# A new order of the calls inside one step of a decoder layer's software pipeline, on TensorE and ScalarE

## The chip, the cores and the metric

The kernel runs on one core of one Trainium2 chip. The metric is the device time of one execution in microseconds, the median over several runs; smaller is better. Engines are called TensorE (PE in the rows), VectorE (DVE), ScalarE (ACT), GpSimd (POOL) and SyncE (SP, which only issues transfers). Each has its own queue of instructions and they meet only through semaphores.

## The reference

A decoder layer on 2048 tokens of 128 features: causal linear attention with 16 heads of 8, a cross term with a context (a matrix of cosines), and a mixture of 8 experts of which each token takes 2. After each of the three a layernorm of the residual sum is taken.

```python
q, k, v = x @ Wq.T, x @ Wk.T, x @ Wv.T            # heads of 8
q, k = elu(q) + 1, elu(k) + 1
kv_cumsum = cumsum(einsum('blhd,blhe->blhde', k, v), axis=1)
k_cumsum = cumsum(k, axis=1)
out = einsum('blhd,blhde->blhe', q, kv_cumsum) / clip(einsum('blhd,blhd->blh', q, k_cumsum), 1e-6)
x = layernorm(x + out @ Wo.T)
v, t = x @ Wv.T + bv, ctx @ Wt.T + bt
x = layernorm(x + (v @ t.T) / max(|v| |t|, 1e-8))
gate = softmax(x @ gate_w); the two best experts of each token, their scores made to sum to 1
h = gelu(x @ w1[e] + b1[e]); y = h @ w2[e] + b2[e]
x = layernorm(x + weighted sum of the two y)
```

There are 16 sequences of 128 tokens, so one tile of 128 tokens is one sequence, and each cumulative sum is one product with a triangular matrix of ones (`upto`).

## The kernel before

The 16 tiles go through attention, cross term and gating in 8 pairs. This first phase is a software pipeline written out by hand: `pipeline` calls `step(n, ...)` for n = 0 to 7 on each engine, and in step n the attention of pair n, the output projection and first norm of pair n-1, the cross term and second norm of pair n-2, and the gating and scatter of pair n-3 run beside each other. Steps 0, 1, 2 and 7 are written out; 3 to 6 come from a loop of two steps. A tail then finishes the last pairs, and a second phase takes the scattered rows through the experts, 23 slots of 256 rows; a last short phase adds the two results of each token and norms them. Each engine's queue is in the order in which its own `step` calls its functions; there is no scheduler. A function waits for semaphores at its start, and what stands behind it in the same queue waits with it.

The calls that matter here, in the order of before. The names after the colon are the tiles by which the rows show them.

TensorE, `step`: `cum_k(n)`; `attend(n-1, 0)` (L633, transposes of `prod`); `turn_x2(n-3)` (L673, of `pay`); `turn_x1(n-2)` (L650, of x1); `cum_kv(n, 0)` (L625, one matmul of 512 columns; it waits until VectorE has written the outer products of the tile); `cross_v(n-2)` (L658); `gate(n-3)` (L682); `cum_kv(n, 1)`; `cross_dots(n-2)` (L663 and L664, four matmuls); `attend(n-1, 1)`; `project(n+1)` (L610, q, k and v of the next pair; it waits for the transposed input `xT_sb`); `out_proj(n-1)` (L642, it waits for ScalarE's `oT`); `positions(n-3)`; `cum_kv(n, 2)`; `cum_kv(n, 3)`. In step 1 alone, the context's inverse norms are turned into rows: `ctx_turn` (L593) ahead of the second `cum_kv`, then `ctx_row(0)` to `ctx_row(3)` (L599, four matmuls each) spread over the rest. `ctx_row(0)` waits for `itnT`, which ScalarE writes in `ctx_turned`.

ScalarE, `step`: `x2T_out`, `x1T_out`, `v_out` (copies of what TensorE has turned or projected; `v_out` writes vT and vsq, L920 and L921); `gate_exp`; `high_w1` of four experts in step 1 and of four in step 2 (L956, the float16 high part of w1: it depends on a load from long before, and VectorE's `split_w1` follows it); `cosine_scale` (L948, `wcos`, it waits for GpSimd's `ivn`); in step 1 `ctx_turned` (L883) and `ctx_row_out`; `oT_out` (L902); `qkv_out(n+1)` (L892 to L897: four passes over the output of `project`, of which e_qk is the exponential); `norm2` (L931), `norm1` (L909).

VectorE, `step` (not touched): `q_dot_sum`, `outer(n, 1)` (L1083), the attention's `weigh(n, 0)` and `weigh(n, 1)` (L1117, products with what `cum_kv` has summed) with the gating's `gate_top` between them, `cross_norm(n-2)` (L1159, vn, it waits for `cross_dots`), the rest of the gating, `split_w1`, `cosines` (L1163, it waits for `wcos`), `residual1(n-1)` (L1126, r, it waits for `out_proj`), statistics and moments, the row numbers, `weigh(n, 2)`, `shifts` (L1147, nmr, it waits for GpSimd's `rstd`), `weigh(n, 3)`, `outer(n+1, 0)`.

GpSimd, `step` (not touched): `ivn_of`, `residual2`, `features(n+1)` (L490, phi of the next pair, it waits for e_qk), `rstd_of` (L477 and L479), then four scatters. SyncE, `step` (not touched): `load_xT(n+1)` (L352), `load_x(n)`, a fill of scattered rows with zeros, and `keep_x2(n-2)` (L360), which waits for `norm2` of the same step; so the next `load_xT` goes out after it.

Of the kernel before, what the change touches and what calls it, by code (L numbers as in the profile page):

```python
# [39 lines left out]
def decoder_layer(nc, x, xT, ctxT, w_qkvT, w_oT, w_xvT, b_v, w_tT, b_t, gate_w, w1, b1T, w2, b2, out):  # L40
# [25 lines left out]
    with ExitStack() as ctx:  # L66
# [222 lines left out]
        def at(n, k):  # L289

            return isinstance(n, int) and n == k
# [31 lines left out]
        def at_least(eng, s, value):  # L323

            if not isinstance(value, int) or value > 0:
                eng.wait_ge(s, value)
# [248 lines left out]
        def _(pe):  # L575
# [8 lines left out]
            def ctx_norms():  # L584
                pe.wait_ge(tread, 2 * (T // 512))
                for b in range(TILES):
                    last = pe.matmul(GATE[:, b:b + 1], tsq[:, b * P:(b + 1) * P], ones[0:XH, 0:1], start=True, stop=True)
                last.then_inc(tnorm, 1)
# [6 lines left out]
            def ctx_row(c):  # L595
                pe.wait_ge(itnT_ok, 1)
                at_least(pe, itnrow_ok, c - 1)
                for b in range(4):
                    last = pe.matmul([DOT, GATE][c % 2][:, b * P:(b + 1) * P], pick[:, 4 * c + b, :], itnT[:, :],  # L599
                                     start=True, stop=True)  # L600
                last.then_inc(itnrow_ps, 1)

            def project(n, p, h):
                if at(n, 0):
                    pe.wait_ge(ld_wqkv, 16)
                pe.wait_ge(ld_xT[p], 16 * (h + 1))
                at_least(pe, qkv_read, 3 * n)
                at_least(pe, kcum_read, n)
                for t in range(2):
                    last = pe.matmul(QKV[:, t, 0:3 * P], xT_sb[p][:, t * P:(t + 1) * P], wqkv[:, :], start=True, stop=True)  # L610
                last.then_inc(qkv_ps, 1)

            def cum_k(n, p):
                if at(n, 0):
                    pe.wait_ge(consts, 9)
                pe.wait_ge(phi_ok, n + 1)
                pe.wait_ge(qkv_read, 3 * (n + 1))
                for t in range(2):
                    last = pe.matmul(QKV[:, t, 3 * P:4 * P], upto[:, :], phi[p][:, t, P:2 * P], start=True, stop=True)
                last.then_inc(kcum_ps, 1)  # L620

            def cum_kv(n, u):
                pe.wait_ge(kv_ok, 2 * n + u // 2 + 1)
                at_least(pe, prod_ok, 4 * n + u - 1)
                pe.matmul(CUM[u % 2][:, :], upto[:, :], kv[:, u // 2, (u % 2) * 512:(u % 2 + 1) * 512],  # L625
                          start=True, stop=True).then_inc(cum_ps, 1)

            def attend(m, t):

                pe.wait_ge(prod_ok, 4 * m + 2 * t + 2)  # L630
                at_least(pe, oT_ok, m)
                for d in range(HD):
                    last = pe.matmul(TR[:, t * P:(t + 1) * P], prod[:, t, d * P:(d + 1) * P], ident[:, :],  # L633
                                     start=(d == 0), stop=(d == HD - 1), is_transpose=True)
                last.then_inc(oT_ps, 1)
# [32 lines left out]
            def turn_x2(m, q):  # L668
                pe.wait_ge(x2_ok, 2 * (m + 1))
                pe.wait_ge(vT_ok, 2 * PAIRS if at(m, PAIRS - 2) or at(m, PAIRS - 1) else 2 * (m + 1))  # L670
                pe.wait_ge(y_read, min(m + 2, PAIRS - 1) if isinstance(m, int) else m + 2)
                for t in range(2):
                    last = pe.transpose(MM[:, t * P:(t + 1) * P], pay[q][:, t, 0, 0:P], ident[:, :])  # L673
                last.then_inc(x2T_ps, 1)

            def gate(m):
                pe.wait_ge(x2T_ok, m + 1)
                pe.wait_ge(pos_read, m + 1)
                if at(m, PAIRS - LEFT):
                    pe.wait_ge(cnt_read, 1)  # L680
                for t in range(2):
                    last = pe.matmul(GATE[:, t * EXPERTS:(t + 1) * EXPERTS], x2T[:, t * P:(t + 1) * P], gw[:, :],  # L682
                                     start=True, stop=True)
                last.then_inc(gate_ps, 1)
# [16 lines left out]
            def step(n, p, h, s0, s1, s2, s3, s4):  # L701
                if at(n, 1):
                    pe.wait_ge(ld_w, 16 * W_LOADS)
                if at(n, 2):
                    pe.wait_ge(itnrow_ok, 4)
                if s1:
                    cum_k(n, p)
                if s2:
                    attend(n - 1, 0)
                if s4:  # L710
                    turn_x2(n - 3, 1 - p)
                if s3:
                    turn_x1(n - 2, p)
                if s1:
                    cum_kv(n, 0)
                if s3:
                    cross_v(n - 2, s4)
                if s4:
                    gate(n - 3)
                if at(n, 1):  # L720
                    ctx_turn()
                if s1:
                    cum_kv(n, 1)
                if s3:
                    cross_dots(n - 2)
                if at(n, 1):
                    ctx_row(0)
                if s2:
                    attend(n - 1, 1)
                if at(n, 1):  # L730
                    ctx_row(1)
                if s0:
                    project(n + 1, 1 - p, h + p)
                if at(n, 0):
                    ctx_norms()
                if s2:
                    out_proj(n - 1)
                if s4:
                    positions(n - 3, 1 - p)
                if at(n, 1):  # L740
                    ctx_row(2)
                if s1:
                    cum_kv(n, 2)
                if at(n, 1):
                    ctx_row(3)
                if s1:
                    cum_kv(n, 3)

            project(0, 0, 0)
            ctx_project()  # L750
            pipeline(pe, step)


# [112 lines left out]
        def _(act):  # L866
# [19 lines left out]
                act.wait_ge(itnrow_ps, c + 1)  # L886
                act.activation(itn_row[:, c * 512:(c + 1) * 512], [DOT, GATE][c % 2][:, :], ACT.Copy).then_inc(itnrow_ok, 1)

            def qkv_out(n):
                act.wait_ge(qkv_ps, n + 1)  # L890
                at_least(act, phi_ok, n)
                act.activation(n_qk[:, :, :], QKV[:, :, 0:2 * P], ACT.Relu, scale=-1.0).then_inc(neg_ok, 1)  # L892
                act.activation(r_qk[:, :, :], QKV[:, :, 0:2 * P], ACT.Relu).then_inc(qkv_read, 1)
                act.wait_ge(neg_ok, n + 1)
                act.activation(e_qk[:, :, :], n_qk[:, :, :], ACT.Exp, scale=-1.0).then_inc(qkv_read, 1)
                at_least(act, kv_ok, 2 * n)
                act.activation(v_sb[:, :, :], QKV[:, :, 2 * P:3 * P], ACT.Copy).then_inc(qkv_read, 1)  # L897
# [19 lines left out]
            def v_out(m):  # L917
                act.wait_ge(vT_ps, m + 1)
                at_least(act, dot_ps, m)
                act.activation(vT[:, :], MM[0:XH, 0:2 * P], ACT.Identity, bias=bv[:, :]).then_inc(vT_ok, 1)  # L920
                act.activation(vsq[:, :], MM[0:XH, 0:2 * P], ACT.Square, bias=bv[:, :]).then_inc(vT_ok, 1)  # L921
# [17 lines left out]
            def gate_exp(m):  # L939
                act.wait_ge(gdif_ok, m + 1)  # L940
                at_least(act, w_ok, m)
                act.activation(share[:, :, 1], gdif[:, :], ACT.Exp).then_inc(gexp_ok, 1)
# [15 lines left out]
            def step(n, p, h, s0, s1, s2, s3, s4):  # L958
                if s4:
                    x2T_out(n - 3)  # L960
                if s3:
                    x1T_out(n - 2)
                    v_out(n - 2)
                if s4:
                    gate_exp(n - 3)
                if isinstance(n, int) and n in SPLIT_AT:
                    for e in SPLIT_AT[n]:
                        high_w1(e)
                if s3:
                    cosine_scale(n - 2)  # L970
                if at(n, 1):
                    ctx_turned()
                    ctx_row_out(0)
                if s2:
                    oT_out(n - 1)
                if at(n, 1):
                    ctx_row_out(1)
                if s0:
                    qkv_out(n + 1)
                if at(n, 1):  # L980
                    ctx_row_out(2)
                    ctx_row_out(3)
                if s3:
                    norm2(n - 2, p, h - 1, p)
                if s2:
                    norm1(n - 1, 1 - p)

            qkv_out(0)
            ctx_out()
            pipeline(act, step)  # L990

# [550 lines left out]
```

## Time and profile before

| what | value |
|---|---|
| median of 3 runs | 257.99 us (257.97 to 258.85) |
| the profiled execution's own time | 257.74 us |
| its span, first to last instruction | 255.9 us |
| busy: TensorE, its weight loads, VectorE, ScalarE, GpSimd | 198.3, 146.5, 146.4, 116.2, 130.3 us |
| mean granted TensorE clock | 0.938 of full speed |

The profiled execution took 1.84 us more than its span, and is 0.25 us under the median. Times in the rows are microseconds from the span's start. A float32 matmul of the program stands as two records in the trace (x2 is one call of `cum_kv`). The duration of a record holds its way through the array, which overlaps the next record; how fast TensorE goes on is read from one start to the next.

### The profile page before, as it was taken

Reading aid. Unit: us, or ns where it says so; the run is one execution under the profiler, and the core shown is the slowest. Engines: PE = TensorE matmul, PEld = TensorE weight load, DVE = VectorE, ACT = ScalarE, POOL = GpSimd, SP = SyncE. Lnnn points to the kernel's source line nnn. Section 1 sums busy time; section 2 is a strip of 40 time slices with the busy share of each in tenths; the row PEclk is TensorE's granted clock in tenths of the full one; section 3 lists DMA queues with packets and bytes.
Section 4 is the critical chain, followed back from the end, with each engine's and each line's share of the span. In section 5 each row is a group of like instructions: output and inputs, shape, how many; then the busy total and the mean of one; then the engine's idle time right before and its main releaser. Section 6 shows DMA issues by size and latency. Waiting matters only on the chain.

```text
span 255.9 us, 5402 instructions
## 1 busy us (share of the span) xinstructions
PE 198.3 (78%) x1314; PEld 146.5 (57%) x1315; DVE 146.4 (57%) x567; ACT 116.2 (45%) x281; POOL 130.3 (51%) x154
## 2 busy tenths in 40 slices
PE   2799999979697979796987699799999999920000
PEld 1237585636354545454755588789999999920000
DVE  0234787987978879796557663244433334322960
ACT  2456053844535353543752444545666655500171
POOL 8401301232758576664774675535555555570760
PEclk9997699999999999999999999999999999995555
DMA  6999929106080808070113222212222221116531
GB/s 179 329 314 323 330 73 317 38 28 204 23 250 10 255 8 251 14 230 1 62 35 87 81 75 84 85 42 85 86 73 84 83 79 59 40 51 190 154 106 51
DMA packets 31348, 31.17 MB, mean 122 GB/s; under 512 B 3216, under 2 KB 27792, under 8 KB 31232
## 3 DMA queue, kind: packets, MB, share of 16 engines
q1 hardware_dynamic: 26224, 23.66, 31.6%
q0 software_dynamic: 2528, 5.22, 5.8%
q10 hardware_dynamic: 2576, 2.06, 2.9%
q8 instruction: 9, 0.15, 0.3%
q14 instruction: 11, 0.09, 0.1%
HBM read 13.10 MB, written 16.78 MB: 117 GB/s over the span
## 4 chain that ended last, share of the span: by engine, by line
PE 38%; DVE 12%; POOL 11%; issue 9%; ACT 4%; DMA 2%; POOLq 1%; DVEq 1%; ACTq 0%
PE ps L827 15%; PE ps L811 4%; POOL x_rows L506 4%; PE ps L813 4%; PE ps L812 4%; POOL rstd L479 2%; PE ps L642 2%; PE ps L797 2%; PE ps L625 1%; ACT pay L931 1%; DMA y_in<-y_rows 1%; PE ps L633 1%; POOL rstd L572 1%; DVE st L1131 1%; POOL ivn L483 1%
## 5 line engine op out<-in xcount | busy, mean ns | idle before, releaser
L554 POOL DMA_INDIRECT y_rows<-prod,ridx x46 | 44.0, 957 | 33.8 <-DVE ridx L1426 26.2
L1021 ACT ACTIVATE g_sb<-ps,b_sb 128x256 f32<-128x256 f32 x92 | 36.0, 474 | 29.9 <-PE ps L813 29.9
L827 PE MATMUL ps<-w_sb,g_sb 128*128 x368 | 45.1, 276 | 0.0
L827 PEld LDWEIGHTS ps<-w_sb,g_sb 128*128 128x128 f32 x368 | 42.9, 192 | 0.7 <-issue 0.4
L506 POOL DMA_INDIRECT x_rows<-pay,rowi x32 | 35.3, 1102 | 11.6 <-issue 7.5
L1436 DVE TENSOR_TENSOR ysum<-ps,b_sb 128x256 f32<-128x256 f32 x23 | 9.8, 424 | 45.2 <-PE ps L827 45.2
L625 PE MATMUL ps<-kv,upto 128*128 128x512 f32 x64 | 34.6, 646 | 0.4 <-DVE kv L1083 0.4
L811 PE MATMUL ps<-xeT,w_hi 128*128 128x256 f16 x92 | 25.1, 273 | 3.9 <-DVE xeT L1420 1.5
L812 PE MATMUL ps<-xeT,w_hi 128*128 128x256 f16 x92 | 25.1, 273 | 0.0
L813 PE MATMUL ps<-xeT,w_lo 128*128 128x256 f16 x92 | 25.1, 273 | 0.0
L1117 DVE TENSOR_TENSOR prod<-qn,ps 128x512 f32<-128x512 f32 x32 | 21.6, 683 | 5.0 <-PE ps L625 3.8
L1083 DVE TENSOR_TENSOR kv<-phi,v_sb 128x1024 f32<-128x1024 f32 x16 | 19.5, 1217 | 0.1
L931 ACT ACTIVATE pay<-r,nmr,rstd 128x256 f32<-128x256 f32 x16 | 8.7, 594 | 23.5 <-DVE nmr L1147 23.5
L633 PE MATMUL ps<-ident,prod 128*128 128x128 f32 x128 | 17.7, 283 | 1.4 <-DVE prod L1117 1.4
L610 PE MATMUL ps<-wqkv,xT_sb 128*128 128x384 f32 x32 | 13.2, 539 | 4.9 <-DMA xT_sb<-xT_dram 4.9
L633 PEld LDWEIGHTS ps<-ident,prod 128*128 128x128 f32 x128 | 14.9, 146 | 3.0 <-DVE prod L1117 1.6
L483 POOL TENSOR_TENSOR ivn<-vn,half 128x2 f32<-128x2 f32 x8 | 6.1, 758 | 20.2 <-DVE vn L1159 20.1
L1043 ACT ACTIVATE itn_row<-w_raw,nmr,rstd 128x128 f32<-128x128 f32 x16 | 6.7, 482 | 19.9 <-DVE nmr L1479 19.9
L625 PEld LDWEIGHTS ps<-kv,upto 128*128 128x128 f32 x64 | 10.7, 198 | 6.0 <-issue 5.1
L811 PEld LDWEIGHTS ps<-xeT,w_hi 128*128 x92 | 9.0, 97 | 6.3 <-issue 5.4
L1014 ACT ACTIVATE xeT<-ps 128x256 f16<-128x256 f32 x23 | 8.8, 385 | 7.3 <-PE ps L797 7.3
L1442 DVE TENSOR_SCALAR prod<-ysum,wrow 128x128 f32<-128x128 f32 x46 | 11.1, 289 | 0.8
(159 smaller groups left out, 369.9 us busy)
## 6 DMA issues: line engine op xcount, KB each, us to landing
x_rows<-padding SPq DMA_DIRECT2D x9, 1040.0 KB, 6.8
kv<-x_rows SPq DMA_DIRECT2D x23, 130.0 KB, 2.1
w_raw<-w_dram SPq DMA_DIRECT2D x1, 2048.0 KB, 9.6
xT_sb<-xT_dram SPq DMA_DIRECT2D x8, 128.0 KB, 3.6
x_sb<-x_dram SPq DMA_DIRECT2D x8, 128.0 KB, 2.8
x_all<-pay SPq DMA_DIRECT2D x8, 128.0 KB, 2.2
x_rows<-padding SPq DMA_DIRECT2D x1, 910.0 KB, 5.2
ctx_sb<-ctxT_dram ACTq DMA_DIRECT2D x1, 768.0 KB, 6.5
```

The costliest lines, as they stand in the source:

```text
L506: pool.indirect_dma_start(x_rows, bass.IndirectOffsetOnAxis(ap=rowi[q][:, c:c + 1], axis=0), pay[q][:, c // TOP, c % TOP, :], None).then_i ...
L554: pool.indirect_dma_start(y_rows, bass.IndirectOffsetOnAxis(ap=ridx[r][:, t:t + 1], axis=0), y_sb[r][:, t, :], None).then_inc(returned[r], 16)
L610: last = pe.matmul(QKV[:, t, 0:3 * P], xT_sb[p][:, t * P:(t + 1) * P], wqkv[:, :], start=True, stop=True)
L625: pe.matmul(CUM[u % 2][:, :], upto[:, :], kv[:, u // 2, (u % 2) * 512:(u % 2 + 1) * 512], start=True, stop=True).then_inc(cum_ps, 1)
L633: last = pe.matmul(TR[:, t * P:(t + 1) * P], prod[:, t, d * P:(d + 1) * P], ident[:, :], start=(d == 0), stop=(d == HD - 1), is_transpose= ...
L811: pe.matmul(o, hi, xeT[r % 2][:, 0:ET], start=True, stop=False)
L812: pe.matmul(o, hi, xeT[r % 2][:, ET:2 * ET], start=False, stop=False)
L813: last = pe.matmul(o, w1_lo[:, bass.ds(e * FF + f * P, P)], xeT[r % 2][:, 0:ET], start=False, stop=True)
L827: last = pe.matmul(y_bank(j, r)[:, t * P:(t + 1) * P], g, w2_sb[:, bass.ds(e * FF + f * P, P)], start=(f == 0), stop=(f == FC - 1))
L1021: act.activation(g_sb[r % 2][:, f * ET:(f + 1) * ET], h_bank(j, r)[f], ACT.Gelu, bias=b1_sb[:, bass.ds(e * FC + f, 1)], scale=1.0 / W1_SCA ...
L1083: dve.tensor_tensor(o, k, v, ALU.mult).then_inc(kv_ok, 1)
L1117: dve.tensor_tensor(prod[:, t, half_u * 512:(half_u + 1) * 512].rearrange("p (d h e) -> p d h e", d=4, e=HD), q.broadcast_to([P, 4, HEADS, ...
```

## The change

In TensorE's `step`: `cum_kv(n, 0)` goes ahead of `turn_x2` and `turn_x1`; `cum_kv(n, 1)` goes to the place where `cum_kv(n, 0)` was, between `turn_x1` and `cross_v`; `project(n+1)` goes from behind `attend(n-1, 1)` to behind `gate`, ahead of `cross_dots` (and of `ctx_turn` in step 1); `cum_kv(n, 2)` goes ahead of `out_proj` and `positions` (in step 1 with `ctx_row(2)` ahead of it). In ScalarE's `step` the four passes of `qkv_out(n+1)` are cut in two, `qk_out` (n_qk, r_qk) and `ev_out` (e_qk, v_sb); they go from behind `oT_out` to both sides of `gate_exp`, ahead of `high_w1`, `cosine_scale`, `ctx_turned` and `oT_out`. Instructions, waits and data are the same.

```diff
+                if s1:
+                    cum_kv(n, 0)
                 if s4:
                     turn_x2(n - 3, 1 - p)
                 if s3:
                     turn_x1(n - 2, p)
                 if s1:
-                    cum_kv(n, 0)
+                    cum_kv(n, 1)
                 if s3:
                     cross_v(n - 2, s4)
                 if s4:
                     gate(n - 3)
+                if s0:
+                    project(n + 1, 1 - p, h + p)
                 if at(n, 1):
                     ctx_turn()
-                if s1:
-                    cum_kv(n, 1)
                 if s3:
                     cross_dots(n - 2)
...
-                if s0:
-                    project(n + 1, 1 - p, h + p)
                 if at(n, 0):
                     ctx_norms()
+                if at(n, 1):
+                    ctx_row(2)
+                if s1:
+                    cum_kv(n, 2)
                 if s2:
                     out_proj(n - 1)
                 if s4:
                     positions(n - 3, 1 - p)
-                if at(n, 1):
-                    ctx_row(2)
-                if s1:
-                    cum_kv(n, 2)
...
                 if s3:
                     x1T_out(n - 2)
                     v_out(n - 2)
+                if s0:
+                    qk_out(n + 1)
                 if s4:
                     gate_exp(n - 3)
+                if s0:
+                    ev_out(n + 1)
                 if isinstance(n, int) and n in SPLIT_AT:
                     for e in SPLIT_AT[n]:
                         high_w1(e)
...
-                if s0:
-                    qkv_out(n + 1)
```

ScalarE's queue in step 1 before, from the last pass of pair 1 (written in step 0) on; w_hi is `high_w1`, itnT `ctx_turned`, itn_row `ctx_row_out`:

```order
L897 ACTIVATE v_sb<-ps 128x256
L956 ACTIVATE w_hi<-w_raw 128x512 x4
L883 ACTIVATE itnT<-ps 16x128
L887 ACTIVATE itn_row<-ps 128x512
L902 ACTIVATE oT<-ps 128x256
L887 ACTIVATE itn_row<-ps 128x512
L892 ACTIVATE n_qk<-ps 128x512
L893 ACTIVATE r_qk<-ps 128x512
L895 ACTIVATE e_qk<-n_qk 128x512
L897 ACTIVATE v_sb<-ps 128x256
```

The same stretch in the changed kernel (its lines are numbered 2 higher behind `qk_out`):

```order
L899 ACTIVATE v_sb<-ps 128x256
L892 ACTIVATE n_qk<-ps 128x512
L893 ACTIVATE r_qk<-ps 128x512
L897 ACTIVATE e_qk<-n_qk 128x512
L899 ACTIVATE v_sb<-ps 128x256
L958 ACTIVATE w_hi<-w_raw 128x512 x4
L883 ACTIVATE itnT<-ps 16x128
L887 ACTIVATE itn_row<-ps 128x512
L904 ACTIVATE oT<-ps 128x256
L887 ACTIVATE itn_row<-ps 128x512 x3
```

The four passes over the projection of pair 2 now stand ahead of w_hi and itnT.

TensorE's queue in step 1, as a difference (+ is the changed kernel); L610 is `project(2)`, L593 `ctx_turn`, L599 `ctx_row`:

```order
 L633 MATMUL ps<-ident,prod 128x128 x8
-L625 MATMUL ps<-kv,upto 128x512
+L625 MATMUL ps<-kv,upto 128x512 x2
+L610 MATMUL ps<-wqkv,xT_sb 128x384 x2
 L593 MATMUL ps<-ident,itn 16x128
-L625 MATMUL ps<-kv,upto 128x512
 L599 MATMUL ps<-itnT,pick 128x128 x4
 L633 MATMUL ps<-ident,prod 128x128 x8
-L599 MATMUL ps<-itnT,pick 128x128 x4
-L610 MATMUL ps<-wqkv,xT_sb 128x384 x2
+L599 MATMUL ps<-itnT,pick 128x128 x8
+L625 MATMUL ps<-kv,upto 128x512
```

`project(2)` has gone from behind the second of the four `ctx_row` to ahead of `ctx_turn`, and the third `ctx_row` and `cum_kv(1, 2)` now stand ahead of `out_proj(0)`, which follows.

TensorE's queue in a step of the loop, as a difference; the first row shown follows `attend(n-1, 0)`, and behind the last stands `cross_dots` (ISA rows are register work):

```order
+L623 ISA
+L326 ISA
+L625 MATMUL ps<-kv,upto 128x512
 L673 MATMUL ps<-ident,pay 128x128 x2
 L650 MATMUL ps<-ident,x 128x128 x2
-L623 ISA
-L326 ISA
 L625 MATMUL ps<-kv,upto 128x512
 L658 MATMUL ps<-x1T,wxv 64x256
 L682 MATMUL ps<-gw,x2T 128x8 x2
-L625 MATMUL ps<-kv,upto 128x512
+L610 MATMUL ps<-wqkv,xT_sb 128x384 x2
```

One `cum_kv` stands ahead of the two turns, one behind them, and `project` is between `gate` and `cross_dots`.

## Rows read from the trace of the kernel before

**Rows 1.** Profile page, part 4: the chain that ended last, by engine.

```profile
PE 38%; DVE 12%; POOL 11%; issue 9%; ACT 4%; DMA 2%; POOLq 1%; DVEq 1%; ACTq 0%
```

**Rows 2.** Timeline, TensorE, step 5 (start, us, engine, line, what, idle before).

```profile
82.91 0.44 PE L650 MATMUL ps<-ident,x 128*128 128x128 f32 x2 [0.33 <-ACT x L909]
83.19 1.04 PE L625 MATMUL ps<-kv,upto 128*128 128x512 f32 x2
84.16 0.65 PE L658 MATMUL ps<-x1T,wxv 128*64 128x256 f32 x2
84.74 0.61 PE L682 MATMUL ps<-gw,x2T 128*128 128x8 f32 x4
85.20 1.10 PE L625 MATMUL ps<-kv,upto 128*128 128x512 f32 x2
86.24 0.38 PE L663 MATMUL ps<-ones,vsq 64*128 64x1 f32 x2
...
86.93 0.46 PE L664 MATMUL ps<-tT,vT 64*128 x2
...
88.25 1.46 PE L610 MATMUL ps<-wqkv,xT_sb 128*128 128x384 f32 x4
89.72 0.71 PE L642 MATMUL ps<-wo,oT 128*128 128x128 f32 x4
```

**Rows 3.** Timeline, VectorE, from the shifts of step 4 to those of step 5.

```profile
80.66 0.16 DVE L1147 SCALAR_TENSOR_TENSOR nmr<-mv,rstd 128x4 f32<-128x4 f32 x1 [0.41 <-POOL rstd L479]
...
81.36 1.22 DVE L1083 TENSOR_TENSOR kv<-phi,v_sb 128x1024 f32<-128x1024 f32 x1
...
87.63 0.15 DVE L1159 TENSOR_SCALAR vn<-ps 128x2 f32<-128x2 f32 x1
...
90.65 0.42 DVE L1126 TENSOR_TENSOR r<-ps,x_sb 128x256 f32<-128x256 f32 x1 [0.79 <-PE ps L642]
...
94.11 0.16 DVE L1147 SCALAR_TENSOR_TENSOR nmr<-mv,rstd 128x4 f32<-128x4 f32 x1 [0.40 <-POOL rstd L479]
```

**Rows 4.** Timeline, ScalarE, step 5.

```profile
88.71 0.69 ACT L948 ACTIVATE wcos<-itn_row,ivn 128x128 f32 x2 [1.56 <-POOL ivn L483]
...
89.82 0.60 ACT L892 ACTIVATE n_qk<-ps 128x512 f32<-128x512 f32 x1 [0.15 <-PE ps L610]
...
91.31 0.39 ACT L897 ACTIVATE v_sb<-ps 128x256 f32<-128x256 f32 x1
```

**Rows 5.** Tile xT_sb in steps 3 to 6: issues (ns; first and last start), transfer times.

```profile
L352 SPq DMA_DIRECT2D xT_sb<-xT_dram x4: 353/407/446, 56.2 to 96.5; - x4
...
DMA to landing us min/median/max: 2.5/2.9/3.3
```

**Rows 6.** Timeline, all engines, step 1.

```profile
21.66 2.19 ACT L956 ACTIVATE w_hi<-w_raw 128x512 f16<-128x512 f32 x4
...
29.90 1.02 PE L625 MATMUL ps<-kv,upto 128*128 128x512 f32 x2
...
31.07 0.27 ACT L883 ACTIVATE itnT<-ps 16x128 f32<-16x128 f32 x1 [7.21 <-PE ps L593]
...
31.82 1.15 PE L599 MATMUL ps<-itnT,pick 16*128 16x128 f32 x8
...
36.41 0.61 PE L642 MATMUL ps<-wo,oT 128*128 128x128 f32 x4
...
37.05 0.42 DVE L1126 TENSOR_TENSOR r<-ps,x_sb 128x256 f32<-128x256 f32 x1 [0.36 <-PE ps L642]
...
41.33 0.69 DVE L1117 TENSOR_TENSOR prod<-qn,ps 128x512 f32<-128x512 f32 x1 [1.28 <-PE ps L625]
```

**Rows 7.** Timeline, VectorE: the shifts of step 2.

```profile
53.81 0.16 DVE L1147 SCALAR_TENSOR_TENSOR nmr<-mv,rstd 128x4 f32<-128x4 f32 x1 [1.15 <-POOL rstd L479]
```

**Rows 8.** Windows at the end (span, PE busy (x), granted clock, DMA share, GB/s).

```profile
226.00:228.00 2.00, 0.00 (x0) 1.00 0.08 33
...
230.00:232.00 2.00, 0.00 (x0) 0.76 0.08 33
```

More of the change, by code:

```diff
@@ L887, in ctx_row_out, with qk_out @@
                 act.activation(itn_row[:, c * 512:(c + 1) * 512], [DOT, GATE][c % 2][:, :], ACT.Copy).then_inc(itnrow_ok, 1)
-            def qkv_out(n):
+            def qk_out(n):
                 act.wait_ge(qkv_ps, n + 1)
@@ L893, in qkv_out, with ev_out @@
                 act.activation(r_qk[:, :, :], QKV[:, :, 0:2 * P], ACT.Relu).then_inc(qkv_read, 1)
+            def ev_out(n):
                 act.wait_ge(neg_ok, n + 1)
@@ L986, in step @@
                     norm1(n - 1, 1 - p)
-            qkv_out(0)
+            qk_out(0)
+            ev_out(0)
             ctx_out()
```

## The prediction

> **What bounds the kernel now.** I read the page's chain of waits first: it is mostly TensorE, with VectorE and GpSimd next [rows 1]. The changed steps all lie in the first 121 us, so the rest of the work went into the timelines of that part, one engine after the other, and there one question: what goes round from step to step. I count a step from one `shifts` (nmr) to the next: 80.66 to 94.11, 13.45 us [rows 3]. Between them runs a ring in which each link waits for the one before. nmr lets ScalarE norm, x1 is turned by TensorE at 82.91 after a wait for just that [rows 2], then come `cross_v` and `cross_dots`, VectorE's vn at 87.63, GpSimd's ivn, ScalarE's `wcos` at 88.71 after a wait for ivn [rows 4], then oT, `out_proj` at 89.72 [rows 2], VectorE's r at 90.65 after a wait for it, and after the moments and rstd nmr again [rows 3]. So in a loop step the time is that of this ring. What TensorE does between turn and dots counts in full; what it does from the dots' end to `out_proj` hides behind the ring's way through three other engines.
>
> Step 1 has no ring yet, but a queue: ScalarE makes w_hi at 21.66, when it has nothing else, and sits idle for 7.21 us before itnT at 31.07; `ctx_row(0)` follows at 31.82, `out_proj(0)` at 36.41, r at 37.05 [rows 6].
>
> **The change, part by part.**
>
> *ScalarE in step 1.* n_qk of pair 2 now stands ahead of w_hi and itnT, and it needs `project(2)`. That is behind two calls of `cum_kv`, of which the first starts at 29.90 [rows 6]. A call of `cum_kv` takes 0.97 (83.19 to 84.16) [rows 2], so `project(2)` starts at 31.8 and ends 1.46 later [rows 2], at 33.3. The four passes take 1.75 to the next instruction (89.82 to 91.31, and most of 0.39) [rows 4]: 35.1. Then w_hi, 2.19 less some overlap [rows 6]: 37.2. Then itnT, 0.27: `ctx_row(0)` starts at 37.5 in place of 31.82, and TensorE stands idle for about 4.1 us ahead of it. From there to `out_proj(0)`, before: `ctx_row`, `attend`, `ctx_row` and `project`, 31.82 to 36.41, 4.6 us [rows 6]. After: `project` (1.4) is out, one `ctx_row` (1.1) and one `cum_kv` (0.97) are in, 5.2 us. So `out_proj(0)` starts at 42.7 and r comes at 43.4 instead of 37.05, 6.3 later. From r to `weigh(1, 3)` went 4.28 us, and 1.28 of them were a wait for `cum_kv(1, 3)` (37.05 to 41.33) [rows 6], which now has gone by before. So it starts at 46.35 instead of 41.33: **5.0 us late**. The outer product that opens step 2 stands right behind it (0.6) and takes 1.22 [rows 3]: 48.15.
>
> *Step 2.* `cum_kv(2, 0)` starts at 48.2, and then come `turn_x1` (0.28, 82.91 to 83.19), `cum_kv` (0.97), `cross_v` (0.58), and `project(3)` at 51.0 [rows 2]. It ends at 52.5; n_qk to v_sb 1.75, the other four w_hi 2.15, and only then `wcos`, at 56.4. `wcos` to `out_proj` is 1.01 (88.71 to 89.72) [rows 2, 4], `out_proj` to r 0.75 to 0.93, r to nmr 3.46 (90.65 to 94.11) [rows 2, 3]. That is nmr at 61.6, against 53.81 before [rows 7]: **7.8 us late** in all. Before, w_hi of this step lay in the time that ScalarE waited for ivn; now it cannot start until the projection has been read, and it ends after ivn.
>
> *A loop step.* Count from nmr, in step 5. The outer product ends at 1.92 (81.36 + 1.22 - 80.66) [rows 3], so `cum_kv(n, 0)` cannot start before 1.97, while x1 was turned at 2.25 [rows 2, 3]. Now the turns wait behind it: 0.97 for the call, 0.28 for `turn_x2`, so `turn_x1` is at 3.2, `cum_kv(n, 1)` at 3.5, `cross_v` at 4.47, `gate` at 5.05, `project` at 5.5 (0.46 for `gate`, 84.74 to 85.20). But the input of `project` is asked for at 56.2 in step 3 (nmr 53.81) and 96.5 in step 6 (nmr 94.11), 2.4 after nmr in both, and lands 2.5 to 3.3 us later [rows 3, 5, 7]: 4.9 to 5.7. SyncE's queue is not changed and stands behind `norm2` there, so this stays. I take 0.2 us of wait on average: 5.7. Dots start at 7.0 (1.29 for `project`) and end 1.15 later (86.24 to 86.93 + 0.46) [rows 2], at 8.15; vn at 8.2 in place of 6.97. `wcos` comes 1.08 after vn (87.63 to 88.71) [rows 3, 4]: 9.27. ScalarE has its four passes and `gate_exp` done by 9.15, just in time. `out_proj` 10.3, r 11.15, against 10.0 before (90.65 - 80.66) [rows 3]: +1.15. `cum_kv(n, 2)` ahead of `out_proj` costs nothing: TensorE is through with it at about 10.0, and what hides it is the wait for oT, 0.3 us wide. What is given back: the four passes end at 9.15 in place of 11.04 (91.31 + 0.39 - 80.66) [rows 3, 4], so phi may be out of the way of rstd sooner. Of VectorE's 0.40 of wait for rstd [rows 3] I take 0.1, as phi stays behind `residual2` in GpSimd's queue, which hangs on the cosines. Sum: 1.15 - 0.1 = **1.05 us a step, 4.2 for the four**. For this term the bounds are 0.2 (the project hidden, the turns still behind the outer product) and 1.6 a step (the input of `project` late by its issue as well).
>
> *Step 7.* It has no `project`; the extra `cum_kv` ahead of `cross_v` takes the dots to 6.0, where they wait for vsq, in place of 5.6 (86.24 - 80.66) [rows 2, 3]: **0.4 us**.
>
> *The tail* hangs on the last nmr and is the same work; nothing in it is hidden behind anything that the change leaves in place, so it passes the delay on in full, and so do the experts.
>
> Sum against the profiled execution's own time: 257.74 + 7.8 + 4.2 + 0.4 = **270.1 us**; I say 270. That execution is 0.25 under the median of the runs shown.
>
> **One rule against the trace: the clock.** The windows at the end show TensorE without a matmul and the granted clock still 1.00 (2.4 GHz) in 226 to 228, then 0.76 in 230 to 232, so on its way to 0.50 (1.2 GHz) [rows 8]. By this, a stand of some 4 us in step 1 need not lower it. The Trainium skill, page "TensorE: Matmul & The Clock Gate", section "HAM oscillation — how this bites in real kernels", says that a wait which outlasts the monitor's window sets the engine back to half clock and that the next stretch of work starts slow. By that rule the work after the stand would be slower than in the sum above; it is the third rival below.
>
> **The rivals.**
>
> 1. *Only the first steps lose.* In the loop the swap on TensorE comes out even, as one `cum_kv` and `project` have changed places and the four passes leave ScalarE's late part free. For it: about the same work lies between turn and `out_proj`. Against: `project` now lies ahead of the dots, in the ring. Time 257.74 + 7.8 = 265.5.
>
> 2. *Faster.* The mechanism would be phi: e_qk comes earlier in the step, so phi could be made ahead of the cosines, `rstd_of` starts at once and VectorE loses its wait for rstd (0.40) and for oT's late `out_proj` (0.79) [rows 3], 1.2 us a step, about 6 us over five steps. It decides if the dots are not later than now, vn at or under 7.0 us after nmr, and if w_hi in steps 1 and 2 is hidden. Time 252. Against: `residual2` stands ahead of phi in GpSimd's queue, and itnT cannot be had before w_hi. If w_hi costs its 7.8 but the loop gives 6 back, it is 259.5, on the edge of no change.
>
> 3. *The clock falls in step 1.* The 5.2 us from `ctx_row(0)` to `out_proj(0)` would run at half speed for a part: between 0 and 5.2 us more, middle 2.6: 272.7. For it: the stand is new, and 4.1 us long. Against: the clock was still full early in the idle time at the end [rows 8], and it had been full for long before.
>
> 4. *The project waits for its input*, at 1.6 us a step: 270.1 + 2.2 = 272.3. For it: the input is there at 4.9 to 5.7 and is wanted at 5.5; the transfer shares the queues with the fills.
>
> **How the numbers follow.** Forecast 0.58; only the first steps 0.15; the clock 0.12; the input 0.09; faster or even 0.06. The predicted time is that of the first. The range takes in rivals 1, 3 and 4: 265 to 273.5; beyond lie rival 2, part of the low end of rival 1 and the far end of rival 3, together near 2 in 10. A measurement of this kernel can tell about 0.5% (1.3 us) from no change. Faster by more than that: 0.03; within it: 0.03; slower: 0.94.
>
> **What would show it.** Right: itnT at about 37.2 with a ScalarE idle time of some 11 us ahead of n_qk, not of itnT; a stand of TensorE ahead of L599 of about 4 us; the first `residual1` at 43.4; w_hi ahead of `wcos` in step 2; nmr of step 2 at 61.6; then nmr every 14.5 us, with vn at 8.2 and a wait of VectorE for L664 of about 1 us in each; the rest moved as a whole. Wrong: `ctx_row(0)` before 36 (the first term falls), steps of 13.4 us (the loop term falls), granted clock under 1.00 in 36 to 44 us (rival 3), `project` idle before it on the transfer of xT_sb by over 0.5 us (rival 4), or steps shorter than 13.4 (rival 2).

## The result, and the profile after

The changed kernel takes 279.73 us (median of 4 runs, 279.23 to 282.31) against 258.42 beside it: ratio 1.0825, 95% interval 1.0728 to 1.0921. Slower, as forecast, but by 21 us and not by 12, and outside the stated range of 265.0 to 273.5. Medians here and below are of all runs; a ratio leaves out the runs of either kernel that lie more than 1.5% above its fastest. Its profiled execution has a span of 277.4 us against 255.9, and a mean granted clock of 0.885 against 0.938.

Step 1, timeline of all engines in the changed kernel (it answers to [rows 6]):

```profile
32.65 0.60 ACT L892 ACTIVATE n_qk<-ps 128x512 f32<-128x512 f32 x1 [11.33 <-PE ps L610]
...
34.41 2.19 ACT L958 ACTIVATE w_hi<-w_raw 128x512 f16<-128x512 f32 x4
36.48 0.25 ACT L883 ACTIVATE itnT<-ps 16x128 f32<-16x128 f32 x1
...
36.78 2.07 PE L599 MATMUL ps<-itnT,pick 16*128 16x128 f32 x8 [4.06 <-ACT itnT L883]
38.79 1.97 PE L633 MATMUL ps<-ident,prod 128*128 128x128 f32 x8
40.69 3.78 PE L599 MATMUL ps<-itnT,pick 16*128 16x128 f32 x16
44.39 2.08 PE L625 MATMUL ps<-kv,upto 128*128 128x512 f32 x2
46.26 1.06 PE L642 MATMUL ps<-wo,oT 128*128 128x128 f32 x4
...
47.36 0.42 DVE L1131 TENSOR_TENSOR r<-ps,x_sb 128x256 f32<-128x256 f32 x1 [9.79 <-PE ps L642]
...
51.97 1.22 DVE L1088 TENSOR_TENSOR kv<-phi,v_sb 128x1024 f32<-128x1024 f32 x1
```

A stand is a stretch in which TensorE has nothing that it may start. The one ahead of `ctx_row(0)` is there, 4.06 us long, and ScalarE's idle time of 11.33 us now lies ahead of n_qk. What the prediction did not have is the next rows: `ctx_row` takes 2.07 where it took 1.15 [rows 6], and from the start of `ctx_row(0)` to `out_proj(0)` it is 9.5 us and not 5.2. The windows of the same stretch (columns as in [rows 8]):

```profile
34.00:36.00 2.00, 0.00 (x0) 0.98 0.00 0
36.00:38.00 2.00, 1.22 (x5) 0.50 0.00 0
...
50.00:52.00 2.00, 2.00 (x7) 0.50 1.03 343
52.00:54.00 2.00, 2.00 (x11) 0.75 1.05 342
```

Near the end of the stand, at 35.9, the granted clock goes to 0.50 (1.2 GHz), and it stays there for 17 us, although TensorE works without a pause from 36.8 on. This is the sign that the prediction named for its rival 3.

The loop, TensorE at the start of step 4, and windows around it (they answer to [rows 2]):

```profile
83.09 1.48 PE L625 MATMUL ps<-kv,upto 128*128 128x512 f32 x2 [2.38 <-DVE kv L1088]
84.37 0.63 PE L673 MATMUL ps<-ident,pay 128*128 128x128 f32 x2
84.80 0.63 PE L650 MATMUL ps<-ident,x 128*128 128x128 f32 x2
85.22 1.91 PE L625 MATMUL ps<-kv,upto 128*128 128x512 f32 x2
87.06 0.67 PE L658 MATMUL ps<-x1T,wxv 128*64 128x256 f32 x2
```

```profile
82.00:84.00 2.00, 0.91 (x2) 0.93 0.13 43
84.00:86.00 2.00, 2.00 (x6) 0.50 0.74 178
86.00:88.00 2.00, 2.00 (x7) 0.72 1.06 359
88.00:90.00 2.00, 2.00 (x10) 1.00 0.91 286
```

VectorE's vn and nmr (they answer to [rows 3] and [rows 7]):

```profile
66.48 0.16 DVE L1152 SCALAR_TENSOR_TENSOR nmr<-mv,rstd 128x4 f32<-128x4 f32 x1 [1.00 <-POOL rstd L479]
...
74.57 0.16 DVE L1164 TENSOR_SCALAR vn<-ps 128x2 f32<-128x2 f32 x1 [0.93 <-PE ps L664]
...
81.04 0.16 DVE L1152 SCALAR_TENSOR_TENSOR nmr<-mv,rstd 128x4 f32<-128x4 f32 x1 [0.53 <-POOL rstd L479]
...
90.79 0.16 DVE L1164 TENSOR_SCALAR vn<-ps 128x2 f32<-128x2 f32 x1 [0.67 <-PE ps L664]
...
96.98 0.16 DVE L1152 SCALAR_TENSOR_TENSOR nmr<-mv,rstd 128x4 f32<-128x4 f32 x1 [0.40 <-POOL rstd L479]
```

The first of these steps is the one predicted: vn 8.1 us after nmr, with a wait for the dots of 0.93, and 14.56 us in all. The second begins with a stand of TensorE ahead of `cum_kv(n, 0)` of 2.38 us (in the first it was 1.16), and then the clock is at 0.50 for about 3.4 us (83.7 to 87.1), in just the stretch between turn and dots: vn 9.75 after nmr, 15.94 us in all. The next two steps repeat the pair, 14.88 and 15.98.

Where the 21.5 us of span come from, read at the same events in both traces:

| up to | later than before, us | this stretch | predicted |
|---|---|---|---|
| the outer product that opens step 2 (51.97, before 41.93) | 10.0 | 10.0 | 5.0 |
| nmr of step 2 (66.48, 53.81) | 12.7 | 2.6 | 2.8 |
| nmr of step 6 (127.84, 107.48) | 20.4 | 7.7 | 4.2 |
| nmr of step 7 (141.02, 120.33) | 20.7 | 0.3 | 0.4 |
| the end (277.4, 255.9) | 21.5 | 0.8 | 0 |

### The profile page after: what moved, and what is told of

It is laid out like the page before. It is cut to its first block, busy times and chain, and to the rows that moved or that the text cites. A ratio compares the mean times of both kernels' runs of the same rounds, so it can differ in the third digit from the quotient of the medians.

```text
span 277.4 us, 5402 instructions
## 1 busy us (share of the span) xinstructions
PE 210.5 (76%) x1314; PEld 156.2 (56%) x1315; DVE 146.4 (53%) x567; ACT 116.5 (42%) x281; POOL 129.8 (47%) x154
## 4 chain that ended last, share of the span: by engine, by line
PE 33%; POOL 12%; issue 11%; DVE 10%; ACT 5%; DMA 3%; POOLq 1%; ACTq 0%; DVEq 0%; SPq 0%
PE ps L827 14%; POOL x_rows L506 6%; PE ps L811 4%; PE ps L813 4%; PE ps L812 4%; PE ps L642 2%; PE ps L797 1%; ACT wcos L950 1%; POOL rstd L479 1%; POOL ivn L483 1%; DVE st L1136 1%; POOL rstd L572 1%; DMA y_in<-y_rows 1%; DVE st L1180 1%; DVE r L1131 1%
## 5 line engine op out<-in xcount | busy, mean ns | idle before, releaser
L625 PE MATMUL ps<-kv,upto 128*128 128x512 f32 x64 | 40.3, 725 | 10.5 <-DVE kv L1088 10.5
L633 PE MATMUL ps<-ident,prod 128*128 128x128 f32 x128 | 20.2, 309 | 2.2 <-DVE prod L1122 2.2
L633 PEld LDWEIGHTS ps<-ident,prod 128*128 128x128 f32 x128 | 17.2, 163 | 4.0 <-DVE prod L1122 2.5
L610 PE MATMUL ps<-wqkv,xT_sb 128*128 128x384 f32 x32 | 13.5, 549 | 4.8 <-DMA xT_sb<-xT_dram 4.7
L477 POOL TENSOR_SCALAR ve<-mv 128x4 f32<-128x4 f32 (+1 forms) x10 | 2.5, 251 | 30.1 <-DVE mv L1142 24.0
L892 ACT ACTIVATE n_qk<-ps 128x512 f32<-128x512 f32 x8 | 4.8, 597 | 24.4 <-PE ps L610 24.4
```

## The experiments

Each run stands beside runs of the kernel before on the same chip; "before" is their median there.

**w_hi ahead again.** The changed kernel, with

```diff
+                if isinstance(n, int) and n in SPLIT_AT:
+                    for e in SPLIT_AT[n]:
+                        high_w1(e)
                 if s0:
                     qk_out(n + 1)
```

in place of behind `ev_out`.

> The changed kernel with the eight w_hi passes back ahead of the four passes over the projection (in steps 1 and 2). Theory: in the changed kernel TensorE stood idle for 4.06 us in step 1 behind w_hi, itnT, and then worked at the lower clock for some 16 us. Here ctx_row(0) should start at about 34.8 after a stand of about 2 us, the clock should stay 1.00 through step 1, and nmr of step 2 should come near 58.5 instead of 66.5: about 8 us less than the changed kernel, near 271 to 272. Rival (the clock falls for another cause than the long stand, such as the new order of the matmuls): the windows of step 1 still show 0.50 and the time is above 275.

Measured: 274.41 us (before 255.4), ratio 1.077 (1.067 to 1.087). nmr of step 2 came at 58.69, 7.8 us sooner than in the changed kernel. That is the number expected, but by luck. In this execution the low clock of step 0 was over at 24.9 and not at 29.1, and `project(2)`, which does not hang on w_hi, started at 27.06 and not at 31.16: 4.1 us sooner. The shorter queue then gave 2.0 more (`ctx_row(0)` at 30.70 and not at 36.78). And the clock did fall in step 1, which the theory had ruled out:

```profile
28.00:30.00 2.00, 0.72 (x3) 1.00 1.09 335
30.00:32.00 2.00, 1.29 (x9) 0.94 1.10 325
32.00:34.00 2.00, 2.00 (x9) 0.50 0.60 187
```

The stand was 1.98 us here, the clock went to 0.50 one us behind it all the same and stayed until 45.4, and `ctx_row(0)` to `out_proj(0)` took 8.57 us. So the theory's part on the clock, that only the long stand lowers it, falls. What the order itself gives is the 2 us of the stand; the ratios of this run and of the changed kernel (1.0825) overlap.

**Small matmuls in step 1's stand.** The changed kernel with

```diff
                 if at(n, 1):
+                    stay_busy(40)
                     ctx_row(0)
```

where `stay_busy(count)` issues `pe.matmul(MM[:, 2 * P:3 * P], ones16[:, :], before[:, :], start=True, stop=True)` that many times.

> The changed kernel with 40 small bf16 matmuls into an unused part of a PSUM bank ahead of ctx_row(0) in step 1, where TensorE stood idle; nothing else is changed, and they end before itnT is there. Theory (the idle stand lowers the clock): the granted clock stays at or near 1.00 in 34 to 52 us, out_proj(0) starts near 42.0 instead of 46.3, nmr of step 2 near 61.5 instead of 66.5: 274 to 275, 5 us less than the changed kernel. Rival (the delay is a wait and not the clock): the time stays at 279.5.

Measured: 279.11 us (before 255.4), ratio 1.093 (1.082 to 1.103): no gain. Taken alone this speaks for the rival, but its rows do not. The 40 took 2.4 us, a stand of 1.83 us was left, and the clock held through it and through `ctx_row(0)` and `attend`; then it fell, at 40.1, with TensorE at work on `ctx_row(1)` and `ctx_row(2)`:

```profile
33.16 2.40 PE L703 MATMUL ps<-before,ones 128*128 128x128 bf16 x40
37.39 1.15 PE L599 MATMUL ps<-itnT,pick 16*128 16x128 f32 x8 [1.83 <-ACT itnT L888]
38.47 1.09 PE L633 MATMUL ps<-ident,prod 128*128 128x128 f32 x8
39.49 3.25 PE L599 MATMUL ps<-itnT,pick 16*128 16x128 f32 x16
```

nmr of step 2 came at 64.75, 1.7 us sooner than in the changed kernel, and the loop took it back, with a low clock in three of its steps (16.20, 16.27 and 15.88 us). This is inconclusive on the cause, so the next one filled the stands of the loop too.

**The stands filled.** As above with 66 of them in step 1, 28 ahead of `cum_kv(n, 0)` in steps 3 to 7 (into the bank that it then overwrites, behind its own wait), 16 ahead of `attend(7, 1)`. In step 2 a stand of 1.16 and one of 1.92 us are left.

```diff
                 if s2:
                     attend(n - 1, 0)
+                if s4:
+                    stay_busy(n, 28)
                 if s1:
                     cum_kv(n, 0)
```

where `stay_busy` now writes into `CUM[0][:, 0:P]`, behind a wait for `prod_ok`.

> The changed kernel with small bf16 matmuls added where TensorE stands idle: 66 ahead of ctx_row(0) in step 1 (the stand filled to its end), 28 ahead of cum_kv(n, 0) in steps 3 to 7 (into the bank that cum_kv(n, 0) then writes), 16 ahead of attend(7, 1). In the run with 40 of them the clock held through the first ctx_row and fell two matmul groups later, after a stand of 1.83 us. Theory (it is the idle stands that let the clock fall): granted clock 1.00 from 31 to 150 us, out_proj(0) near 42.3, steps of 14.5 to 14.9 us throughout, total 270 to 271, the sum of the prediction. Rival (the order of the matmuls after the stand is enough, with or without it): the clock is at 0.50 again in 40 to 50 us, and the total is 275 or more.

Measured: 267.64 us (before 256.6), ratio 1.048 (1.038 to 1.059), against the changed kernel's 1.0825, with 222 matmuls more. nmr in the loop came at 58.54, 73.03, 87.45, 102.49 and 116.86: steps of 14.5, 14.4, 15.0 and 14.4, the 16 us are gone, and every window from 42 to 150 shows 1.00. So it is the clock behind the stands that made the steps 4 and 6 long: 3.0 us over the four steps. nmr of step 2 came 7.9 us sooner than in the changed kernel, but 3.3 of these were there by `project(2)` (27.82, 31.16), ahead of the filling: this execution has no low clock in step 0. Step 1 has still a fall, a shorter one, behind no stand over 0.4 us:

```profile
34.00:36.00 2.00, 2.00 (x18) 1.00 0.03 8
36.00:38.00 2.00, 2.00 (x16) 0.87 0.00 0
38.00:40.00 2.00, 2.00 (x5) 0.50 0.00 0
40.00:42.00 2.00, 2.00 (x12) 0.78 0.00 1
```

**TensorE's order alone**, with ScalarE's `step` of before (TensorE's diff is the one shown ahead of the prediction).

> TensorE's new order with ScalarE's order of before. Theory: step 1 has no stand (about 1 us later at nmr of step 2 to 2 us), but the loop keeps both its losses, the later dots (1.15 us a step) and the lower clock in every other step (1.3 more): nmr of step 2 near 55.5, period 14.6 to 16, total 264 to 268. Rival (the loop's loss comes from ScalarE's passes ahead of wcos): the loop is back at 13.5 us a step and the total is 258 to 260.

Measured: 269.42 us (before 255.4), ratio 1.056 (1.048 to 1.064), 1.4 us above the expected totals. nmr of step 2 at 55.98, then steps of 14.56, 14.54, 14.92 and 15.93. The three at full clock are as long as those of the changed kernel (14.56 and 14.88), so what they lose is TensorE's order, and ScalarE's passes ahead of `wcos` cost nothing in them. But only one of the four steps has the low clock, and not two, and from step 4 on the stands ahead of `cum_kv(n, 0)` are 1.7 to 2.0 us and not 2.3 to 2.4. Up to nmr of step 2 ScalarE's order cost 10.5 us (66.48 - 55.98), the low clock included.

In step 1 the same matmuls in the same order followed a stand of 0.35 us, and no window from 30 to 102 is under 1.00:

```profile
33.52 1.15 PE L599 MATMUL ps<-itnT,pick 16*128 16x128 f32 x8 [0.35 <-ACT itnT L883]
...
38.57 0.61 PE L642 MATMUL ps<-wo,oT 128*128 128x128 f32 x4
```

From `ctx_row(0)` to `out_proj(0)` this is 5.05 us, against 9.48 in the changed kernel. TensorE waits for nothing in either stretch, so the difference of 4.4 us is the price of the low clock there.

**The loop alone.** Steps 0 to 2 in the order of before on both engines:

```diff
+            def step(n, *rest):
+                (first if isinstance(n, int) and n < 3 else later)(n, *rest)
```

where `first` is the step of before and `later` that of the change.

> Steps 0 to 2 in the order of before on both engines, steps 3 to 7 in the new order. Theory: the first steps end as before (nmr of step 2 near 53.8), then steps of 14.6 to 14.9 and, where the clock falls, of 15.9, together 5 to 8 us more: 263 to 266. Rival (the loop only pays when the first steps have left something late): steps of 13.5, total near 258.

Measured: 264.36 us (before 256.6), ratio 1.033 (1.018 to 1.048). nmr from 50.74 (step 2): steps of 14.56, 15.99, 16.20 and 14.29, those of 16 with the clock at 0.50 in 68 to 70 and 86 to 88, behind stands of 2.38 and 2.27 us; behind one of 2.40 in the next step it held. The loop pays by itself.

**project alone**, the kernel before with

```diff
+                if s0:
+                    project(n + 1, 1 - p, h + p)
                 if s3:
                     cross_dots(n - 2)
...
-                if s0:
-                    project(n + 1, 1 - p, h + p)
```

> The kernel before with project(n + 1) moved ahead of cross_dots, and nothing else. Theory (what lies between turn and dots counts in full): vn comes 8.1 us after nmr in place of 6.97, steps of 14.5 us, total 261 to 264. Rival (project is hidden and the two cum_kv ahead of the turns make the loss): steps of 13.5, total near 258.

Measured: 264.34 us (before 256.6), ratio 1.034 (1.024 to 1.044). Steps of 14.40, 14.45, 14.91 and 14.30, clock 1.00 in all of them: 1.1 us a step. In these steps `project` waited 0.24 to 0.90 us for its input, most in the one of 14.91. Step 2 took 17.2 us, with the clock at 0.50 in 40 to 44; it fell at 38.5, with TensorE at work without a stand from 30 us on.

**The two cum_kv alone**, the kernel before with

```diff
+                if s1:
+                    cum_kv(n, 0)
                 if s4:
                     turn_x2(n - 3, 1 - p)
                 if s3:
                     turn_x1(n - 2, p)
                 if s1:
-                    cum_kv(n, 0)
+                    cum_kv(n, 1)
...
-                if s1:
-                    cum_kv(n, 1)
```

> The kernel before with cum_kv(n, 0) moved ahead of the two turns and cum_kv(n, 1) to where it was, and nothing else. Theory: the turns come 0.95 us later behind the outer product, the dots 0.4 us later (they wait for vsq), out_proj 0.3: steps of 13.7 to 13.8, total 259 to 260. Rival (the stand ahead of cum_kv(n, 0), 2 us wide, is what lets the clock fall, whatever else): some steps of 15 us with the clock at 0.50 in them, total 262 to 264.

Measured: 258.92 us (before 256.6), ratio 1.010 (1.004 to 1.017). Steps of 13.82, 13.77, 13.85 and 13.78, as expected. None of the five stands ahead of `cum_kv(n, 0)` from step 3 on, 1.67 to 1.70 us long, was followed by the low clock. It fell once, in step 7, 7 us later and at a shorter stand:

```profile
115.83 1.22 PE L642 MATMUL ps<-wo,oT 128*128 128x128 f32 x4 [1.03 <-ACT oT L902]
```

The kernel before has the same stand of 1.03 us: in the trace of the next run the clock falls at it too (112.4), and in the trace of the rows above it holds (116.25). So this fall is not the work of the moved calls.

**The kernel before again**, for its trace.

> The kernel before once more, for its trace on this chip: its runs beside the experiments went from 252.6 to 260.5 us. Theory (the clock's fall at 22 to 29 us and in stands of TensorE differs from run to run): the nmr of step 2 moves with the fall in 22 to 29 us, 51 without it and 54 with it, and the steps stay at 13.4. Rival: the steps themselves differ.

Measured: 254.63 us (252.61 to 259.19, 8 runs). Same steps, 13.37 to 13.47, but nmr of step 2 at 49.87 in place of 53.81. The windows of this trace, TensorE, in step 0:

```profile
24.00:26.00 2.00, 1.40 (x13) 1.00 1.09 309
26.00:28.00 2.00, 2.00 (x6) 1.00 1.10 354
```

The same window in the trace that the prediction was made from:

```profile
24.00:26.00 2.00, 2.00 (x4) 0.50 1.09 321
```

Behind the one-column matmuls of `ctx_norms` the clock falls in some executions and not in others, and this is worth 3.9 us (53.81 - 49.87). The runs of the kernel before spread over 8 us on this chip, so it is about half of that.

**The dense sums ahead of the norms in step 0.** The kernel before with

```diff
                 if at(n, 0):
+                    cum_kv(n, 2)
+                    cum_kv(n, 3)
                     ctx_norms()
```

and VectorE's read of the norms at the end of its step 0.

> The kernel before with cum_kv(0, 2) and cum_kv(0, 3) ahead of ctx_norms in step 0 (and VectorE's read of the norms at the end of its step 0). In the kernel before the granted clock was 0.50 from about 23 to 29 us, after the 32 one-column matmuls of ctx_norms, and in two of the runs of this study (the sums ahead alone; the stands filled) it was not. Theory: the dense sums run at 2.4 GHz and step 1 opens 1 to 3 us sooner: nmr of step 2 at 51 to 53 instead of 53.8, total 254 to 256. Rival: the context's row of norms comes later and holds ctx_row(0), nothing is gained: 257 to 259.

Measured: 257.08 us (before 257.8), ratio 1.015 (1.003 to 1.027): no gain. The clock was low at other times instead, in 10 to 14, 24 to 28 and 38 to 42.

**The ring made shorter.** The kernel before with, on ScalarE, TensorE and VectorE (GpSimd's `features` taken out):

```diff
+                if s2 and not at(n, 1):
+                    oT_out(n - 1)
                 if s3:
                     cosine_scale(n - 2)
...
+                if s2:
+                    out_proj(n - 1)
                 if s0:
                     project(n + 1, 1 - p, h + p)
...
                 if s1:
                     weigh(n, 2)
+                if s0 and not (at(n, 0) or at(n, 1)):
+                    features(n + 1, 1 - p)
```

> The kernel before with the ring made shorter instead of longer: oT_out ahead of cosine_scale (not in step 1), out_proj ahead of project, and phi of pairs 3 to 7 on VectorE behind weigh(n, 2) in place of GpSimd. Theory (out_proj is held by wcos ahead of oT and by project): r comes up to 0.7 us sooner in each step, phi does not hold rstd any more; VectorE has 0.6 more work a step: steps of 12.9 to 13.2 us in place of 13.4, total 255 to 257. Rival (VectorE becomes the bound, or e_qk behind the later project holds the outer product): steps of 13.4 to 13.8, total 258 to 260.

Measured: 254.81 us (before 257.8), ratio 0.989 (0.977 to 1.001). Steps of 12.80, 12.88, 12.91 and 12.65, but in the profiled execution the clock was at 0.50 in the tail, 134 to 142. It was run once more:

> The shorter ring once more, for more runs beside the kernel before. Theory: steps of 12.8 to 12.9 us again, and the mean of its runs 2 to 3 us under the mean of the runs of before. Rival: the gain of the steps is taken back by the clock in the tail in most runs, and the means are equal within 1 us.

Measured: 251.78 us (before 254.9), ratio **0.983 (0.975 to 0.990)**, steps of 12.82, 12.88, 12.92 and 12.65. Its step 4, timeline of all engines:

```profile
71.74 0.38 ACT L900 ACTIVATE oT<-ps 128x256 f32<-128x256 f32 x1 [1.38 <-PE ps L631]
...
72.17 0.71 PE L640 MATMUL ps<-wo,oT 128*128 128x128 f32 x4 [0.47 <-ACT oT L900]
72.25 0.69 ACT L946 ACTIVATE wcos<-itn_row,ivn 128x128 f32 x2
```

oT no longer waits behind `wcos`, nor `out_proj` behind `project`. The mean of all its runs is 253.3 us against 255.7. So this version is faster than the kernel before, and the change lengthened the same ring that is shorter here. Its three edits were made together; what each of them gives was not measured.

With the step 0 order added:

> The two before it together. Theory: the gains add, 252 to 255. Rival: they do not, and it is no better than the better of the two.

Measured: 255.03 us (before 257.8), ratio 1.008 (1.003 to 1.014), steps of 12.80 to 12.91: no better than the ring alone. For this run and the one of step 0 the ratio and the medians point to opposite sides, so neither shows a gain from the new order of step 0.

## Why the prediction was wrong, point by point

*The bound.* Right: a ring from nmr to nmr, in which what lies between turn and dots counts in full. `project` alone put there cost 1.1 us a step. This much of the slowdown was foreseen with its mechanism.

*ScalarE in step 1.* The queue was read rightly: `ctx_row(0)` at 36.8 (37.5 said), a stand of 4.06 (4.1 said). The term was 5.0 and measured 10.0. What failed is that the work behind the stand was priced at full clock: 9.5 us in place of 5.2 from `ctx_row(0)` to `out_proj(0)`. The 5.2 itself was sound, as the run with TensorE's order alone shows: 5.05 at full clock. The sum took rival 3 at nothing, and the low clock cost 4.4 us in this stretch, near rival 3's upper end (5.2). The slower `out_proj` and `cum_kv(1, 3)` behind it cost more still: the wait for `cum_kv(1, 3)`, which was to be gone, was 1.00 us (`weigh(1, 3)` at 51.37). Against rival 3 stood that the clock "had been full for long before"; this was not so. In the trace that the prediction was made from it was 0.50 in 24 to 26 and came back only at 29.7, less than 4 us ahead of where the stand was to begin.

*Step 2.* 2.8 said, 2.6 measured, most of it w_hi ahead of `wcos`: `wcos` started at 61.39, right behind the four w_hi, with ivn made at 59.6.

*The loop step.* 1.05 said; 1.15 and 1.4 in the two steps at full clock, 2.5 and 2.6 in the two with the fall. The sum was near in the clean steps, down to vn at 8.1 in the first, and it left out that three of the four steps now have a stand of 2.3 to 2.4 us ahead of `cum_kv(n, 0)`, where before the longest stood ahead of the turns and was 1.2. Rival 3 was tied to step 1 alone, and no rival had the clock in the loop. That is where the upper end of the range, 273.5, came out too low: the same clock was costed at one place of at least three. The input of `project` held it back by 0.20 in step 5, where vn came 0.3 later after nmr than in step 3, so rival 4 was small.

*Phi.* Right: it was done behind `residual2` and gave nothing back that can be seen; VectorE still waited 0.39 to 0.53 for rstd.

*Step 7.* 0.4 said, 0.3 measured. *The tail*, "passes the delay on in full", was off by 0.8: the clock was at 0.50 in 142 to 144, at one more stand (2.24 us). By the next nmr (148.99, before 127.00) the delay was 22.0, and the rest gave 0.5 back.

*The rule against the trace.* I read [rows 8] as leave to take 4 us of stand for free, since there the clock was still 1.00 early in an idle time. But those rows are of another moment, with dense work just ahead of them: the matmuls ended near 225.7 and the clock fell at 231.1, while in step 1 they ended at 32.7 and it fell at 35.9. The Trainium skill, page "TensorE: Matmul & The Clock Gate", section "HAM oscillation — how this bites in real kernels", had it that a wait can set the engine back to half clock and that the next work starts slow. The changed kernel's step 1 agrees (0.50 from 35.9 on, in and behind the stand of 4.06 us). The result in the loop, behind 2.4 us in some steps and not in others, is further than I took it.

With the stands filled, 1.048 was left of 1.0825. On the profiled execution's own footing the sum without a clock term was 270.1; the filled kernel's profiled execution took 267.6, with 1.00 in 22 to 29 us (worth 3.9) and one short fall in step 1. That the remaining difference of 1.4 is just that fall was not shown by itself.

What stays open is what lets the clock fall in step 1. What the low clock costs there is shown, and that the changed kernel's fell inside the new stand; that the stand is its cause is not. The clock fell with the stand filled (37.5 to 40.9), and with `project` alone (38.5), with TensorE at work on `ctx_row`, `attend` and `cum_kv`. It did not fall in the run with TensorE's order alone, which has the same matmuls in the same order there. No run changed these matmuls themselves.

## What to carry to other kernels

Find the ring that goes round the pipeline, and count for each moved call whether it lands inside it or beside it: the same `project` costs 1.1 us a step more on one side of the dots than on the other. Work without a partner to wait for (here w_hi) belongs ahead of anything that waits. When a change opens a stand on TensorE, price all of the work behind it at half clock as one of the bounds, at every place where such a stand comes, not only at the longest. And compare two traces at the point where the moved work begins, not only at its end: here 4 us from a stretch that the edit had not touched looked like its gain.

## What the runs showed of the hardware

- The granted clock fell to 0.50 behind stands of about 2 us in some executions and steps and not in others: in steps 3 to 6 of the changed kernel behind two stands of four (2.38 and 2.40 us), not behind 1.16 and 2.27. In the loop-alone run it fell behind one of 2.27 and not behind one of 2.40.
- It also fell at a stand of 1.03 us in one trace of the kernel before (112.4) and not at the same stand in the other (116.25), and at 38.5 with `project` alone with no stand at all.
- Once low it could stay low with TensorE at work throughout: 36 to 53 us in the changed kernel, over `ctx_row`, the transposes of `attend` and the sums of 512 columns.
- One and the same program, the kernel before, took 252.1 to 260.2 us in 27 runs on one chip. Two of its traces differ by 3.9 us up to step 2, with the clock at 0.50 in one and 1.00 in the other in 24 to 28 us.
